# Cross-attention and feed-forward in split FP32: the low part of layer 1's second half moves from VectorE to GpSimd

**Profiler page.** The page is one execution under the profiler, slowest core; times in us unless marked ns, Lnnn a source line. Parts: engine busy times, 40 slices in busy tenths (PEclk is TensorE's granted clock), DMA queues, the critical chain, the costliest instruction groups (busy, mean ns, idle before and its releaser), DMA issues.

```text
span 251.6 us, 8583 instructions
## 1 busy us (share of the span) xinstructions
PE 233.2 (93%) x3602; PEld 206.3 (82%) x3602; DVE 204.0 (81%) x473; ACT 127.1 (51%) x261; POOL 108.4 (43%) x117
## 2 busy tenths in 40 slices
PE   5676969999999999999999999999999999999892
PEld 4436747898998989898989989898989898988881
DVE  2549699998988888898989888888989898986621
ACT  2423455555473846455554738464555545454431
POOL 2292726374628090826446280908264431312310
PEclk9777999999999999999999999999999999999999
DMA  5795000000001000000000000000000000000000
GB/s 146 182 301 166 4 0 4 3 3 23 4 0 29 0 23 3 21 3 25 3 24 4 0 23 3 23 0 25 3 23 4 23 3 20 3 23 3 22 23 21
DMA packets 12582, 7.63 MB, mean 30 GB/s; under 512 B 1920, under 2 KB 11520, under 8 KB 12544
## 3 DMA queue, kind: packets, MB, share of 16 engines
q1 hardware_dynamic: 11392, 6.75, 9.7%
q10 hardware_dynamic: 1152, 0.33, 0.5%
HBM read 4.98 MB, written 2.10 MB: 28 GB/s over the span
## 4 chain that ended last, share of the span: by engine, by line
PE 81%; issue 7%; DVE 6%; POOL 2%; ACT 1%; DMA 1%; POOLq 1%
PE ffn_ps L353 23%; PE score_ps L246 12%; PE score_ps L287 7%; PE ffn_ps L339 6%; PE score_ps L366 6%; PE misc_ps L306 6%; PE misc_ps L246 5%; PE misc_ps L311 5%; PE score_ps L274 3%; PE score_ps L319 3%; PE misc_ps L265 3%; PE misc_ps L266 3%; DVE row_max L589 2%; DVE shifted L594 1%; DVE inv_den L610 1%
## 5 line engine op out<-in xcount | busy, mean ns | idle before, releaser
L519 POOL TENSOR_TENSOR rs<-ve,minus_half 128x2 f32<-128x2 f32 x32 | 22.6, 707 | 121.2 <-DVE ve L573 121.1
L353 PE MATMUL ffn_ps<-h,w 128*128 128x256 f32 x512 | 73.0, 291 | 0.0
L353 PEld LDWEIGHTS ffn_ps<-h,w 128*128 128x128 f32 x512 | 64.8, 189 | 5.6 <-issue 5.0
L441 ACT ACTIVATE probs<-score_ps 128x512 f32<-128x512 f32 x64 | 37.0, 600 | 41.2 <-PE score_ps L246 41.0
L589 DVE TENSOR_REDUCE row_max<-score_ps 128x8 f32<-128x512 f32 x64 | 41.1, 684 | 9.6 <-PE score_ps L287 9.6
L246 PE MATMUL score_ps<-ident,shifted 128*128 128x128 f32 x256 | 40.0, 281 | 4.1 <-DVE shifted L594 4.0
L594 DVE TENSOR_TENSOR shifted<-score_ps,row_max 128x512 f32<-128x512 f32 x64 | 41.4, 669 | 0.0
L246 PEld LDWEIGHTS score_ps<-ident,shifted 128*128 128x128 f32 x256 | 29.5, 143 | 8.6 <-DVE shifted L594 5.8
L601 DVE SCALAR_TENSOR_TENSOR h<-ffn_ps,h 128x512 fp32r<-128x512 f32 x48 | 31.5, 682 | 6.2 <-ACT h L429 6.2
L429 ACT ACTIVATE h<-ffn_ps 128x512 fp32r<-128x512 f32 x48 | 28.4, 596 | 15.0 <-PE ffn_ps L353 9.5
L610 DVE RECIPROCAL inv_den<-misc_ps 128x256 f32<-128x256 f32 x16 | 28.1, 1755 | 3.6 <-PE misc_ps L311 3.6
(11 more groups left out here) (70 smaller groups left out, 313.2 us busy)
## 6 DMA issues: line engine op xcount, KB each, us to landing
out_dram<-x_all SPq DMA_DIRECT2D x16, 128.0 KB, 1.8
x_all<-in_x_dram SPq DMA_DIRECT2D x1, 512.0 KB, 7.9
ctx_all<-in_ctx_dram SPq DMA_DIRECT2D x1, 512.0 KB, 6.2
x_all<-in_x_dram SPq DMA_DIRECT2D x2, 128.0 KB, 3.3
ctx_all<-in_ctx_dram SPq DMA_DIRECT2D x2, 128.0 KB, 3.3
k_sb<-in_L_ffn_k_dram SPq DMA_DIRECT2D x1, 256.0 KB, 5.4
x_all<-in_x_dram SPq DMA_DIRECT2D x1, 256.0 KB, 6.5
ctx_all<-in_ctx_dram SPq DMA_DIRECT2D x1, 256.0 KB, 6.8
```

Of the source, the lines that this page charges most:

```text
L353: mm = pe.matmul(ffn_ps[f % 2][:, j * CH:(j + 1) * CH], w1[:, k, m * P:(m + 1) * P], h1[:, part, k, :], start=(k == 0 and part == 0), stop ...
L441: act.activation(probs[u][:].rearrange("p a q -> p (a q)"), score_ps[u][:], ACT.Exp, scale=SCALE).then_inc(exp_done[u], 1)
```

**Starting point.**

| | before |
|---|---|
| median of 3 runs | 254.57 us (254.28 to 254.75) |
| profiled execution: time, span | 253.42 us, 251.6 us |
| TensorE busy (3602 matmuls) | 233.2 us, 93% |
| VectorE busy (473 instructions) | 204.0 us, 81% |
| ScalarE busy (261) | 127.1 us, 51% |
| GpSimd busy (117) | 108.4 us, 43% |
| TensorE in the chain that ended last | 81% |

**Task.**

```python
x = x + attention(layernorm(x), ctx, ctx)     # 64 x 64 tokens, width 128, 16 heads
h = layernorm(x)                              # then three layers with weights of +1 and -1
h = concatenate([h, -h]);  h = relu(s0 * (h @ sign(k0))) * 2     # 512 features
h = relu(s1 * (h @ sign(k1))) * 2                                # 512 features
x = x + s2 * (h @ sign(k2))                                      # 128 features
```

**Modification.** ScalarE now treats both halves of layer 1 alike: a whole copy of the relu into one of two buffers `h2_full`, then the high part. GpSimd subtracts for both halves, one after the other, at the end of its turn. VectorE's subtraction for `f = 3` is gone; the two of layer 0 stay. Layer 0 of the next chunk waits for the bank through ScalarE alone, and layer 2 waits for the two GpSimd subtractions.

```diff
-        h2_full = sb("h2_full", [P, 2, CH])
+        h2_full = [sb(f"h2_full{n}", [P, 2, CH]) for n in range(2)]
...
             def layer0(c, f):
...
-                    wait(pe, h2_kept, c)
-                else:
-                    wait(pe, ffn_lo[3], c)
+                wait(pe, h2_kept[f], c)
...
             def layer2(c):
-                pe.wait_ge(h2_lo, c + 1)
-                pe.wait_ge(ffn_lo[3], c + 1)
+                for n in range(2):
+                    pe.wait_ge(h2_lo[n], c + 1)
...
-            def keep_h2(c):
-
-                act.wait_ge(ffn_made[2], c + 1)
-                wait(act, h2_lo, c)
-                act.activation(h2_full[:].rearrange("p m t -> p (m t)"), ffn_ps[0][:], ACT.Relu)
-                act.activation(h2[:, 0, 0:2, :], ffn_ps[0][:].rearrange("p (m t) -> p m t", m=2), ACT.Relu).then_inc(h2_kept, 1)
+            def keep_h2(c, n):
+
+                act.wait_ge(ffn_made[2 + n], c + 1)
+                wait(act, h2_lo[n], c)
+                act.activation(h2_full[n][:].rearrange("p m t -> p (m t)"), ffn_ps[n][:], ACT.Relu)
+                act.activation(h2[:, 0, 2 * n:2 * n + 2, :], ffn_ps[n][:].rearrange("p (m t) -> p m t", m=2), ACT.Relu).then_inc(h2_kept[n], 1)
...
                 if live(i - 5):
-                    keep_h2(i - 5)
+                    keep_h2(i - 5, 0)
                 if live(i - 4):
                     hi_xn2(i - 4)
                 if live(i - 5):
-                    hi_ffn(i - 5, 3)
+                    keep_h2(i - 5, 1)
...
-            def lo_h2(c):
-                pool.wait_ge(h2_kept, c + 1)
-                pool.tensor_tensor(h2[:, 1, 0:2, :], h2_full[:], h2[:, 0, 0:2, :].bitcast(F32), ALU.subtract).then_inc(h2_lo, 1)
+            def lo_h2(c, n):
+                m = slice(2 * n, 2 * n + 2)
+                pool.wait_ge(h2_kept[n], c + 1)
+                pool.tensor_tensor(h2[:, 1, m, :], h2_full[n][:], h2[:, 0, m, :].bitcast(F32), ALU.subtract).then_inc(h2_lo[n], 1)
...
                 if live(i - 5):
-                    lo_h2(i - 5)
+                    lo_h2(i - 5, 0)
+                    lo_h2(i - 5, 1)
...
                     find_max(i - 2, 0)
                     find_max(i - 2, 3)
-                if live(i - 5):
-                    lo_ffn(i - 5, 3)
                 if live(i - 3):
                     invert_den(i - 3)
```

More of the change, by code:

```diff
@@ L182, in program @@
         xn2_turned, xn2_hi = sem("xn2_turned"), sem("xn2_hi")
-        ffn_made, ffn_hi, ffn_lo = sems("ffn_made", 4), sems("ffn_hi", 4), sems("ffn_lo", 4)
-        h2_kept, h2_lo, yt_made, y_made = (sem(n) for n in ("h2_kept", "h2_lo", "yt_made", "y_made"))
+        ffn_made, ffn_hi, ffn_lo = sems("ffn_made", 4), sems("ffn_hi", 2), sems("ffn_lo", 2)
+        h2_kept, h2_lo = sems("h2_kept", 2), sems("h2_lo", 2)
+        yt_made, y_made = sem("yt_made"), sem("y_made")
         kept = {n: sem(f"{n}_kept") for n in ("front_t", "qk", "v", "pv", "wo", "xn2_t", "y_t", "y")}
@@ L425, in hi_ffn @@
             def hi_ffn(c, f):
-                h = h1 if f < 2 else h2
                 act.wait_ge(ffn_made[f], c + 1)
-                m = 2 * (f % 2)
-                act.activation(h[:, 0, m:m + 2, :], ffn_ps[f % 2][:].rearrange("p (m t) -> p m t", m=2), ACT.Relu).then_inc(ffn_hi[f], 1)
-            def keep_h2(c):
-                act.wait_ge(ffn_made[2], c + 1)
-                wait(act, h2_lo, c)
-                act.activation(h2_full[:].rearrange("p m t -> p (m t)"), ffn_ps[0][:], ACT.Relu)
-                act.activation(h2[:, 0, 0:2, :], ffn_ps[0][:].rearrange("p (m t) -> p m t", m=2), ACT.Relu).then_inc(h2_kept, 1)
+                m = 2 * f
+                act.activation(h1[:, 0, m:m + 2, :], ffn_ps[f][:].rearrange("p (m t) -> p m t", m=2), ACT.Relu).then_inc(ffn_hi[f], 1)
+            def keep_h2(c, n):
[3 more added lines that the diff above has]
+                act.activation(h2[:, 0, 2 * n:2 * n + 2, :], ffn_ps[n][:].rearrange("p (m t) -> p m t", m=2), ACT.Relu).then_inc(h2_kept[n], 1)
             def exp(c, u):
@@ L597, in lo_ffn @@
             def lo_ffn(c, f):
-                h = h1 if f < 2 else h2
-                m = 2 * (f % 2)
+                m = 2 * f
                 dve.wait_ge(ffn_hi[f], c + 1)
-                dve.scalar_tensor_tensor(out=h[:, 1, m:m + 2, :], in0=ffn_ps[f % 2][:].rearrange("p (m t) -> p m t", m=2), scalar=0.0,
-                                         in1=h[:, 0, m:m + 2, :].bitcast(F32), op0=ALU.max, op1=ALU.subtract).then_inc(ffn_lo[f], 1)
+                dve.scalar_tensor_tensor(out=h1[:, 1, m:m + 2, :], in0=ffn_ps[f][:].rearrange("p (m t) -> p m t", m=2), scalar=0.0,
+                                         in1=h1[:, 0, m:m + 2, :].bitcast(F32), op0=ALU.max, op1=ALU.subtract).then_inc(ffn_lo[f], 1)
             def lo_xn2(c):
```

**Forecast.** The prediction took TensorE to bound the repeating turns. Its terms were 0 from the middle turns and +0.5 and +1.1 us from the tail: 254.57 + 1.6 = 256.2 us, 80% between 255.1 and 257.0.

**Outcome.** Change in run time: +0.69%.

| | before | with the change |
|---|---|---|
| median of 9 runs | 254.28 us (252.88 to 254.90) | 256.16 us (254.92 to 257.24) |
| profiled execution's span | 251.6 us | 255.0 us |
| VectorE, ScalarE, GpSimd busy | 204.0, 127.1, 108.4 us | 194.3, 134.9, 129.1 us |

The ratio is 1.0069, with a 95% interval of 1.0040 to 1.0097: slower by 1.0 to 2.5 us, likeliest 1.75. The forecast was 256.2 us, +1.6. Ratios and their intervals in this document leave out runs more than 1.5% above the same kernel's fastest, and they are not quotients of the medians, which are of all runs.

A forecast was written before the change was run, and what follows sets the result against it.

The forecast's parts named there:

- The middle turns cost nothing: Middle turns: TensorE is not reached; the GpSimd subtraction ends near 137.1, read at 139.06, about 1.9 us of slack; cost 0.
- The last chunk pays about +1.1 us: Last chunk, relu to last layer: 1.43 us before, new chain 2.6 us, 1.2 more; overlap gives back some 0.1.
- The passes overlap: Last two turns: if ScalarE's two passes overlap a little, each of the two places gives back some 0.1 us.
- The hand-offs: Last chunk's new chain: about 0.1 us, beside two ScalarE passes of 1.2 us and GpSimd's 1.28 us.
- Chunk 14 pays about +0.5 us: One chunk before the last: new chain ends near 240.0, 0.6 us later, delaying closing matmuls; some 0.1 back through overlap.
- The strongest way out: Crowded first turns: VectorE may release transposes earlier, giving back the whole 1.6 us, for 254.4 us; 0.12 for within 0.2%.

**Why the prediction was right.**

The main cause: with the change, TensorE's layer 2 (the last feed-forward layer) of the last two chunks waits for a longer chain, two ScalarE passes and a GpSimd subtraction of 1.26 to 1.28 us, where one ScalarE pass and a VectorE subtraction of 0.69 us had stood, and too little other work is left to fill the wait. From the relu's start to layer 2 it went from 1.95 to 2.54 us for chunk 14 and from 1.43 to 2.52 us for chunk 15: +0.6 and +1.1 us. With the change in the last two chunks alone the kernel took 1.0071 times as long as before (interval 1.0049 to 1.0094); with it in all 16 chunks, 1.0069 times (1.0040 to 1.0097). With the change in the first 14 chunks and not in the last two, the stretch from chunk 13's output copy to the end took 19.7 us, as before; with it in the last two alone 21.4 us, and in all 16 chunks 22.0 us.

- *The middle turns cost nothing, because VectorE's freed time becomes waiting and the subtraction on GpSimd has about 1.9 us of slack.* Right but for a trifle. The reciprocal waits 0.86 us for TensorE in place of 0.27, and the slack measured 2.06 us. The 13 turns between the output copies of chunks 0 and 13 took 174.77 us against 174.67. The 0.1 us came back in each kernel that had the change in chunks 0 to 13. It is not spread over the turns: the copies of chunks 0 to 9 keep their distance within 0.01 us, and 0.07 to 0.09 us fall between those of chunks 9 and 10. What makes it stays open.
- *The last chunk pays about +1.1 us.* Right: 2.52 against 1.43 us. With VectorE subtracting from the extra copy the wait was 1.91 us, so the second ScalarE pass is 0.48 us of it and GpSimd 0.61 us. The passes overlap, as the forecast allowed: the second starts 0.49 us after the first, each taking 0.60. The hand-offs, put at about 0.1 us, were 0.08 and 0.10 us, so the chain came to 0.49 + 0.59 + 0.08 + 1.26 + 0.10 = 2.52 us.
- *Chunk 14 pays about +0.5 us, which the closing turn inherits through the transposed output.* Right: +0.59 us, and the last turn's work followed. Here the second ScalarE pass was free: with VectorE subtracting from the extra copy the wait was 1.92 us against 1.95 before, because before, layer 2 stood behind chunk 15's layer 0, which itself waited for the old subtraction to free its bank.
- *The strongest way out: VectorE, with less to do, releases transposes earlier in the first turns.* It did not happen, and in the filling turns it could not: the subtraction that was taken out ran only from turn 5 on, with chunk 0's layer 1. The changed kernel's start was 1.0 us longer in its trace, but the whole 1.0 us was there at ScalarE's first whole copy of layer 1 (50.43 against 49.44 us), ahead of any changed instruction. From turn 5 on nothing was given back.
- *Not foreseen:* in the changed kernel's trace TensorE's clock fell during the last layer, from the level of 2.4 GHz to that of 1.2, after a wait of 2.56 us. Layer 2 took 1.52 in place of 1.19 us and the last transposes 0.69 in place of 0.44, 0.58 us in all. It is not a sure part of the cost: with the change in the last two chunks alone, the same wait was followed by 1.18 and 0.44 us, and the clock fell only during the last transposes.

Put together, the tail's +2.3 us in that trace is about 0.6 + 1.1 + 0.6 for the two waits and the clock. Where the clock held until the work was nearly done, with the change in the last two chunks alone, it was +1.7 us, next to the forecast of 1.6 and to the 1.75 of the ratio.

That the median of 256.16 us falls on the forecast 256.2 almost to the digit is partly luck. The forecast started from 254.57 us, the median of three runs; over nine runs the kernel before took 254.28. The base was 0.3 us too high and the cost 0.15 us too low by the ratio, 0.3 by the medians.

The Trainium skill, "GPSIMD Engine Reference", section 3.1, gives an elementwise `tensor_tensor` addition as 1.96 times slower on GpSimd than on VectorE at 2048 FP32 elements. This case comes close to it at 512 elements a partition: 1.26 to 1.28 us against 0.69 for the same subtraction from the same copy, 1.8 to 1.9 times.

The Trainium skill, "TensorE: Matmul & The Clock Gate", Part 1, describes the clock's resting state as the throttled one, which activity releases. The fall to the 1.2 GHz level behind the idle wait agrees in kind; that it came during layer 2 in one trace, and only during the last transposes in another with the same wait, is what the runs here add.

**What to carry to other kernels.**

In a software pipeline, work moved to an idle but slower engine is free only while other chunks' work covers the chain that it lengthens; read the slack in a middle turn and again in the last turns, where the same chain stands open. A change that lengthens that chain and does not shorten the bottleneck engine's work can only lose there. Keeping the move for the middle and the short chain for the last two chunks took the loss out of the tail here (19.7 us, as before), but it gained nothing either while TensorE set the pace: the median was 254.14 us beside 253.95.

**What the runs showed of the hardware.**

The same code took very different times to get going. ScalarE's first whole copy of layer 1, which comes ahead of any changed instruction, started between 46.77 and 50.43 us in the six profiled executions, against 174.67 to 174.77 us for the 13 turns behind the first output copy. Differences of 1 us between two spans say nothing here until the start is taken off. One thing that differs in it is the arrival of a bias load. VectorE waited for it until 9.67 us in the trace of the kernel before and until 10.07 with the change:

```profile
9.67 0.29 DVE L671 TENSOR_SCALAR bv_rep<-ones,bv_c 128x128 f32<-128x128 f32 x1 [1.53 <-DMA bv_c<-in_L_xattn_b_v_dram]
```

```profile
10.07 0.29 DVE L670 TENSOR_SCALAR bv_rep<-ones,bv_c 128x128 f32<-128x128 f32 x1 [1.95 <-DMA bv_c<-in_L_xattn_b_v_dram]
```

Over the six kernels this wait ended between 8.73 and 10.31 us, and the second group of input transposes started between 12.40 and 14.38 us, in nearly the same order. But the load is not all of it: the two kernels with the earliest loads, at 8.78 and 8.73 us, came to the first whole copy at 46.77 and 48.95 us. Their granted clock differed in the start. These are the rows of their pages, the one with the earlier copy first, in tenths of full speed over 40 slices of the span:

```profile
PEclk9997999999999999999999999999999999999999
```

```profile
PEclk9657999999999999999999999999999999999997
```

Neither the load nor the clock was varied on purpose, so how much of the spread each makes is not shown.
